# A demodulation's reciprocal root moved from the expert blocks into a recurrence, with three Newton iterations for four

## The chip, the cores and the metric

The kernel runs on 1 core of a Trainium2 chip. The metric is device time in microseconds (us). Two times appear side by side: the span of a profiled execution, from its first to its last instruction, and the times of runs without a profile, which hold a little more than the span. TensorE, VectorE, ScalarE, GpSimd and SyncE are the core's engines; the profile calls them PE (matmul) and PEld (weight load), DVE, ACT, POOL and SP.

## The reference

The input x has 32 batches of 32 tokens with 128 features. Four layers are added to it one after the other.

```
h = tanh(x_t @ Wx + b + h @ Wh)              over 32 tokens;  x = x + h      (layer 0)
the same with other weights, on the new x                     x = x + h      (layer 1)
w = top-2 gate of 4 experts, from means of x over the tokens and a silu of the condition
y = sum_e w_e * mask_e * (gelu(x @ ew1_e + eb1_e) @ ew2_e + eb2_e)
  + gelu(x @ sw1 + sb1) @ sw2 + sb2                           x = x + y      (layer 2)
ys = cond / sqrt(128)
d  = rsqrt((ys*ys) @ (w3*w3) + 1e-8)
x  = x + ((x * ys) @ w3) * d                                                 (layer 3)
```

The change is about d, 32 x 128 numbers that depend on the condition and on w3 alone and are needed by the last layer only.

## The kernel before, in words

Every engine has its own program, written out by hand, and runs it in order; semaphores tie the engines together. All programs walk the same counter of steps, `for s in range(ALL_STEPS)`, and each hangs its work onto steps. x is kept with features on the 128 partitions and tokens times batch along the row (tile xT, then x1T and x2T behind the two recurrences).

**The recurrences.** Step s does token s of recurrence one (TensorE L638 for four tokens' inputs, L644 for the state; ScalarE's tanh L300) and token s - 6 of recurrence two (L655, L661; tanh L304). Every fourth step VectorE adds a piece of four tokens: x1 (`x1_piece`, L418) at steps 3, 7, 11, 15 and on, x2 (`x2_quad`, L427, L431, L433: sum, upper part, remainder) at steps 9, 13 and on. TensorE puts one or two matmuls on constants (`keep_warm`, L604) into each of the first 16 steps.

**The expert blocks.** From step 11 on, `slot(s)` gives every odd step an up projection of a hidden block of 128 rows (`up`, L673 to L675, which waits for x2 pieces) and every even step the down projection of the block three before (`down`, L691 to L693). A product takes three matmuls, because both factors are split into an upper part and a remainder. There are 12 units (an expert and a range of tokens) of four blocks each, 48 blocks, 128 to 512 columns wide. ScalarE makes gelu (L311) and from block 15 on the upper part hid_hi (L316); VectorE makes the remainder hid_lo (`hidden_split`, L450; L446 is the upper part of the early blocks). TensorE's down projection waits for hid_lo. At the end of each unit VectorE weights its result (L479 for units behind the gate, L457 for the shared expert) and GpSimd adds it up (`add_unit`, L263; for units finished ahead of the gate it multiplies by the gate's weight first, L274).

**Expert weights.** They come by DMA from SyncE's queue. At steps 5, 15, 20 and 35 VectorE rounds them to an upper part (`split_weights`, L373, L375), and GpSimd subtracts it (L250, L253).

**The demodulation.** w3 is loaded from GpSimd's queue (L241). At step 8 VectorE makes ys, its squares and those of w3 (`demod_inputs`, L388, L390, L391). At step 10 TensorE multiplies the squares (L750), ahead of that step's other work but behind its recurrence. At step 11 VectorE makes a first guess of the root by a shift and a subtraction on the bits (`demod_guess`, L401, L403, L404), and then the gate's inputs (`gate_inputs`, L381 to L384). At steps 66, 68, 70 and 72 stands one Newton iteration each (`demod_newton`, L408, L409, L410), where every instruction waits for the one before it. The last layer multiplies by the result (L544), having waited for 5 counts of `demod_ready`, one of the guess and four of the iterations.

VectorE's program places all of this in one loop; at a step it does the x1 piece, the x2 piece, the token copies of steps 2 and 4, the one-time work, then splits of weights and hidden blocks, then the unit's end.

Of the kernel before, what the change touches and what calls it, by code (L numbers as in the profile page):

```python
# [47 lines left out]
WARM_STEP = [2] * 2 + [1] * 14  # L48
SMALL_END = FILL0 + 2 * AHEAD + 1
ACT_TOP = 15  # L50


def build(nc, x, cond, wx0, wh0, b0, wx1, wh1, b1, gate_w, gate_b, time_w, time_b,
# [4 lines left out]
    with ctx:  # L58
# [3 lines left out]
        def sem(name):  # L62
            return ctx.enter_context(nc.semaphore(name))
# [82 lines left out]
        demod_in, demod_ps, demod_ready = sem("demod_in"), sem("demod_ps"), sem("demod_ready")  # L146
# [147 lines left out]
        def _(act):  # L294
# [11 lines left out]
            def gelu(k):  # L306
                e, j, _, n = block(k)
                act.wait_ge(hid_mm, k + 1)
                if k >= HB:
                    act.wait_ge(hid_ready, k - HB + 1)  # L310
                nc.scalar.activation(hid[:, k % HB, 0:n], hid_ps[k % HPS][:, 0:n], ACT.Gelu_apprx_tanh,  # L311
                                     bias=bias_col[:, e * NB + j:e * NB + j + 1]).then_inc(hid_act, 1)
                if k >= ACT_TOP:
                    act.wait_ge(hid_act, k + 1)
# [30 lines left out]
        def _(dve):  # L345
# [40 lines left out]
            def demod_inputs():  # L386
                dve.wait_ge(w3_in, 16)
                chained(nc.vector.tensor_scalar(ysT[:], condT, float(D) ** -0.5, None, ALU.mult))  # L388
                y_rep = ysT[:].rearrange("p (t b) -> p t b", t=1).broadcast_to([P, TPT, B])
                nc.vector.tensor_tensor(ys_sq[:], y_rep, y_rep, ALU.mult).then_inc(demod_in, 1)  # L390
                nc.vector.tensor_tensor(w3_sq[:], w3_sb[:], w3_sb[:], ALU.mult).then_inc(demod_in, 1)  # L391
# [6 lines left out]
            def demod_guess():  # L398

                dve.wait_ge(demod_ps, 1)  # L400
                chained(nc.vector.tensor_scalar(s_eps[:], y_ps[1][:, 0:D], EPS, None, ALU.add))  # L401
                half = newton[:, 0, :].bitcast(i32)
                chained(nc.vector.tensor_scalar(half, s_eps[:].bitcast(i32), 1, None, ALU.logical_shift_right))  # L403
                nc.vector.tensor_scalar(demod[:].bitcast(i32), half, -1.0, float(0x5F3759DF), ALU.mult, ALU.add).then_inc(demod_ready, 1)  # L404

            def demod_newton(i):
                dve.wait_ge(demod_ready, i + 1)
                chained(nc.vector.tensor_tensor(newton[:, 0, :], demod[:], demod[:], ALU.mult))  # L408
                chained(nc.vector.scalar_tensor_tensor(newton[:, 1, :], newton[:, 0, :], -0.5, s_eps[:], ALU.mult, ALU.mult))  # L409
                nc.vector.scalar_tensor_tensor(demod[:], newton[:, 1, :], 1.5, demod[:], ALU.add, ALU.mult).then_inc(demod_ready, 1)  # L410
# [126 lines left out]
            def last_layer(g):  # L537
                k0, k1 = GROUPS[g][0:2]
                n = (k1 - k0) * D
                if g == 0:  # L540
                    dve.wait_ge(demod_ready, 5)
                dve.wait_ge(last_ps, 2 * g + 1)
                d_rep = demod[:].rearrange("p (k d) -> p k d", k=1).broadcast_to([P, k1 - k0, D])
                nc.vector.tensor_tensor(o_mm[:, k0:k1, :], rnn_ps[0][:, 0:n].rearrange("p (k d) -> p k d", d=D),  # L544
                                        d_rep, ALU.mult).then_inc(last_mul, 1)
                dve.wait_ge(last_mul, g + 1)
                dve.wait_ge(last_ps, 2 * g + 2)
                for a, b in ((k0, k1),) if g < len(GROUPS) - 1 else ((k, k + 1) for k in range(k0, k1)):
                    nc.vector.tensor_tensor(o_sb[:, a:b, :], rnn_ps[1][:, (a - k0) * D:(b - k0) * D].rearrange("p (k d) -> p k d", d=D),
                                            o_mm[:, a:b, :], ALU.add).then_inc(last_add, 1)  # L550

            for s in range(ALL_STEPS):
                if s < STEPS:
                    if x1_at(s) is not None:
                        x1_piece(x1_at(s))
                    if x2_at(s) is not None:
                        x2_quad(x2_at(s))
                if s == 2:
                    tokens_next()
                if s == 4:  # L560
                    tokens_rest()
                if s == 6:
                    dve.wait_ge(list_ps, 1)
                    nc.vector.tensor_copy(bias_col[:], hid_ps[3][:, 64:64 + NROWS]).then_inc(bias_col_ready, 1)
                if s == 8:
                    demod_inputs()
                if s == 11:
                    demod_guess()
                    gate_inputs()
                if s == 15:  # L570
                    mod_out()
                if s in range(66, 74, 2):
                    demod_newton((s - 66) // 2)
                for e in WEIGHT_ORDER:
                    if SPLIT_STEP[e] == s:
                        split_weights(e)
                if slot(s)[0] is not None:
                    hidden_split(slot(s)[0])
                if unit_end(s) in shared_units:
                    shared_unit(unit_end(s))  # L580
                if unit_end(s) in late_units:
                    late_unit(unit_end(s))
                if s == GATE_STEP - 1:
                    gate_sums()
                if s == GATE_LOGITS + 1:
                    gate_logits()
                if s == GATE_LOGITS + 4:
                    gate_ranks()
                if s == GATE_LOGITS + 7:
                    gate_exp()  # L590
                if s == GATE_LOGITS + 10:
                    gate_weights()
                if s == GATE_SPREAD:
                    dve.wait_ge(wbc_ps, 1)
                    nc.vector.tensor_copy(w_bc[:].rearrange("p e b -> p (e b)"), rnn_ps[1][:, 0:E * B]).then_inc(w_ready, 1)
                for g, (_, _, _, before) in enumerate(GROUPS):
                    if s == (ALL_STEPS - before if g < len(GROUPS) - 1 else ALL_STEPS - 1):
                        last_layer(g)

        @blk.tensor  # L600
        def _(pe):
# [125 lines left out]
            for s in range(ALL_STEPS):  # L727
                if s < T:
                    recurrent_one(s)
                if LAG <= s < STEPS:  # L730
                    recurrent_two(s - LAG)
                if s == 2:
                    tokens_next()
                if s == 4:
                    tokens_rest()
                if s < len(WARM_STEP):
                    if s == SMALL_END:
                        pe.wait_ge(mod_ready, 1)
                    keep_warm(WARM_STEP[s], y_ps[0] if s < SMALL_END else y_ps[1])
                if s == 6:  # L740

                    pe.wait_ge(list_in, 64)
                    nc.tensor.transpose(hid_ps[3][:, 64:64 + NROWS], bias_list[:], ident[0:NROWS, 0:NROWS]).then_inc(list_ps, 1)
                if s == 14:
                    pe.wait_ge(demod_ready, 1)
                    pe.wait_ge(silu_ready, 3)
                    nc.tensor.matmul(y_ps[1][0:B, 0:2 * E], sig[:, 2, :], timew_sb[:], start=True, stop=True).then_inc(mod_ps, 1)
                if s == 10:
                    pe.wait_ge(demod_in, 2)
                    nc.tensor.matmul(y_ps[1][:, 0:D], ys_sq[:].rearrange("p t b -> p (t b)"), w3_sq[:],  # L750
                                     start=True, stop=True).then_inc(demod_ps, 1)
                if s == FILL0:
                    pe.wait_ge(bias_col_ready, 1)
                up_block, down_block = slot(s)
                if up_block is not None:
                    up(up_block)
                if down_block is not None:
                    down(down_block)
                if s == GATE_LOGITS:
                    pe.wait_ge(agg_ready, 3)  # L760
                    for c in range(3):
                        last = nc.tensor.matmul(rnn_ps[0][0:B, 0:E], agg[:, c, :], gatew_sb[:, c, :], start=c == 0, stop=c == 2)
                    last.then_inc(logit_ps, 1)
                if s == GATE_SPREAD:
                    pe.wait_ge(diag_ready, 1)
                    nc.tensor.matmul(rnn_ps[1][:, 0:E * B], ones[:], w_diag[:].rearrange("p e b -> p (e b)"),
                                     start=True, stop=True).then_inc(wbc_ps, 1)
                for g, (_, _, _, before) in enumerate(GROUPS):
                    if s == ALL_STEPS - before:
                        last_layer(g)  # L770
# [25 lines left out]
```

## Time and profile before

| | us |
|---|---|
| median of 3 runs | 113.92 |
| lowest and highest run | 103.92, 114.59 |
| span of the profiled execution | 102.5 |
| the run nearest to this span | 103.92 |
| VectorE busy in the span | 78.1 |
| TensorE busy in the span | 87.4 |
| ScalarE, GpSimd busy | 62.2, 34.3 |
| mean granted TensorE clock | 1.000 |

A share of busy time is a mean over stages with different limits, so the rows below are by stretch. In the timeline a row is a start, a duration, the engine, the line of the kernel and its tiles, and in square brackets the engine's idle time ahead of it with what ended it. "x2" is a count of instructions merged into a row.

### The profile page before, as it was taken

To read this page: it belongs to the slowest core of one execution; us is meant where nothing else is said; L and a number is where in the kernel's file an instruction comes from. 1 tells how busy PE (TensorE), PEld (TensorE's weight loads), DVE (VectorE), ACT (ScalarE), POOL (GpSimd) and SP (SyncE) were. 2 spreads that over 40 slices of the span, in tenths; PEclk is the share of its full clock that TensorE was granted. 3 is DMA by queue.
4 is the path that set the end of the run, shared out by engine and by line. 5 is a ranking of instruction groups with operands and counts; after the bars stand their busy time and mean duration, and the time that the engine had idled before them with its cause. 6 is when DMAs were issued, how large, how long until landed. Compare 5 with 4: busy or idle time off the path is not lost.

```text
span 102.5 us, 1711 instructions
## 1 busy us (share of the span) xinstructions
PE 87.4 (85%) x531; PEld 71.9 (70%) x531; DVE 78.1 (76%) x185; ACT 62.2 (61%) x150; POOL 34.3 (33%) x43
## 2 busy tenths in 40 slices
PE   5978999999986999993599999997697999897820
PEld 2436678889976988771388887884564889797710
DVE  0203686799999969999995888689999868999430
ACT  5032357677773676555538999899296899935000
POOL 4960540055270000794000000597006325672300
PEclk9999999999999999999999999999999999999999
DMA  0586998000000000000000000000000000000221
GB/s 10 157 181 200 247 334 250 1 0 0 3 0 3 6 0 0 0 0 0 0 0 0 0 6 0 0 3 0 0 0 0 0 3 0 6 0 0 75 83 46
DMA packets 6242, 4.14 MB, mean 40 GB/s; under 512 B 511, under 2 KB 5562, under 8 KB 6234
## 3 DMA queue, kind: packets, MB, share of 16 engines
q1 hardware_dynamic: 5910, 3.83, 12.8%
q0 software_dynamic: 192, 0.14, 0.7%
q8 instruction: 4, 0.07, 0.3%
q10 hardware_dynamic: 132, 0.07, 0.2%
q14 instruction: 4, 0.03, 0.1%
HBM read 3.52 MB, written 0.52 MB: 39 GB/s over the span
## 4 chain that ended last, share of the span: by engine, by line
PE 50%; DVE 26%; issue 8%; ACT 4%; SPq 3%; DMA 3%; POOL 1%; POOLq 1%; DVEq 0%
DVE hid_lo L450 9%; PE y_ps L691 6%; PE rnn_ps L644 5%; PE hid_ps L673 5%; PE y_ps L692 5%; PE y_ps L693 5%; PE hid_ps L675 5%; PE hid_ps L674 5%; PE rnn_ps L661 4%; DMA x_tok<-in_x 3%; DVE hid_hi L446 3%; PE y_ps L604 3%; DVE up_hi L373 2%; DVE dn_hi L375 2%; PE rnn_ps L655 2%
## 5 line engine op out<-in xcount | busy, mean ns | idle before, releaser
L450 DVE TENSOR_TENSOR hid_lo<-hid,hid_hi 128x512 fp32r<-128x512 f32 (+5 forms) x48 | 33.2, 707 | 4.9 <-ACT hid_hi L316 3.9
L311 ACT ACTIVATE hid<-hid_ps,bias_col 128x512 f32<-128x512 f32 (+5 forms) x48 | 27.3, 569 | 13.9 <-PE hid_ps L675 12.8
L691 PE MATMUL y_ps<-hid_hi,dn_hi 128*128 128x512 f32 (+5 forms) x48 | 17.8, 370 | 4.3 <-DVE hid_lo L450 4.2
L316 ACT ACTIVATE hid_hi<-hid 128x512 fp32r<-128x512 f32 (+4 forms) x33 | 17.9, 542 | 1.0
L673 PE MATMUL hid_ps<-x_hi,up_hi 128*128 128x512 f32 (+5 forms) x48 | 17.6, 366 | 0.0
L300 ACT ACTIVATE h<-rnn_ps,cond_col 128x32 f32<-128x32 f32 x32 | 9.2, 286 | 12.5 <-PE rnn_ps L644 12.4
L674 PE MATMUL hid_ps<-x_lo,up_hi 128*128 128x512 f32 (+5 forms) x48 | 16.3, 339 | 0.0
L692 PE MATMUL y_ps<-hid_hi,dn_lo 128*128 128x512 f32 (+5 forms) x48 | 16.3, 339 | 0.0
L693 PE MATMUL y_ps<-hid_lo,dn_hi 128*128 128x512 f32 (+5 forms) x48 | 16.2, 338 | 0.0
L675 PE MATMUL hid_ps<-x_hi,up_lo 128*128 128x512 f32 (+5 forms) x48 | 16.2, 338 | 0.0
L250 POOL TENSOR_TENSOR up_lo<-up_raw,up_hi 128x512 fp32r<-128x512 f32 x5 | 7.1, 1430 | 26.9 <-DVE up_hi L373 26.9
L691 PEld LDWEIGHTS y_ps<-hid_hi,dn_hi 128*128 128x128 f32 x48 | 9.1, 189 | 7.4 <-issue 2.7
L263 POOL TENSOR_TENSOR mix<-mix,wy 128x512 f32<-128x512 f32 (+3 forms) x6 | 7.6, 1265 | 14.9 <-DVE wy L479 11.7
L661 PE MATMUL rnn_ps<-h,wh_sb 128*128 128x32 f32 x64 | 11.7, 265 | 0.4 <-ACT h L304 0.4
L644 PEld LDWEIGHTS rnn_ps<-h,wh_sb 128*128 128x128 f32 x64 | 9.8, 190 | 2.7 <-ACT h L300 2.4
L644 PE MATMUL rnn_ps<-h,wh_sb 128*128 128x32 f32 x64 | 11.2, 257 | 0.3 <-ACT h L300 0.3
L604 PE MATMUL y_ps<-warm_src 128*128 128x512 bf16 x27 | 10.2, 442 | 1.1 <-DVE warm_src L346 1.1
L304 ACT ACTIVATE h<-rnn_ps,cond_col 128x32 f32<-128x32 f32 x32 | 9.2, 287 | 3.0 <-PE rnn_ps L661 2.7
L661 PEld LDWEIGHTS rnn_ps<-h,wh_sb 128*128 128x128 f32 x64 | 9.7, 190 | 1.3 <-ACT h L304 1.1
L673 PEld LDWEIGHTS hid_ps<-x_hi,up_hi 128*128 128x128 f32 x48 | 9.1, 189 | 1.2 <-issue 0.2
L674 PEld LDWEIGHTS hid_ps<-x_lo,up_hi 128*128 128x128 f32 x48 | 9.1, 189 | 0.9
L693 PEld LDWEIGHTS y_ps<-hid_lo,dn_hi 128*128 128x128 f32 x48 | 9.0, 188 | 0.9
(125 smaller groups left out, 123.8 us busy)
## 6 DMA issues: line engine op xcount, KB each, us to landing
up_raw<-in_L_cond_ew SPq DMA_DIRECT2D x4, 256.0 KB, 5.7
dn_raw<-in_L_cond_ew SPq DMA_DIRECT2D x4, 256.0 KB, 6.0
x_tok<-in_x SPq DMA_DIRECT2D x4, 112.0 KB, 2.9
out<-o_sb SPq DMA_DIRECT2D x7, 64.0 KB
up_raw<-in_L_cond_sw SPq DMA_DIRECT2D x1, 256.0 KB, 2.7
dn_raw<-in_L_cond_sw SPq DMA_DIRECT2D x1, 256.0 KB, 3.1
wh_sb<-in_L_cond_Wh SPq DMA_DIRECT2D x2, 64.0 KB, 2.6
x_tok<-in_x SPq DMA_DIRECT2D x1, 64.0 KB
```

Source lines behind the costliest of these rows:

```text
L311: nc.scalar.activation(hid[:, k % HB, 0:n], hid_ps[k % HPS][:, 0:n], ACT.Gelu_apprx_tanh, bias=bias_col[:, e * NB + j:e * NB + j + 1]).the ...
L316: nc.scalar.activation(hid_hi[:, k % HB, 0:n], hid[:, k % HB, 0:n], ACT.Identity).then_inc(hid_top_act, 1)
L450: nc.vector.tensor_tensor(hid_lo[:, k % HB, 0:n], hid[:, k % HB, 0:n], hid_hi[:, k % HB, 0:n].bitcast(f32), ALU.subtract).then_inc(hid_rea ...
L604: nc.tensor.matmul(into[:].rearrange("p (r c) -> p r c", c=P), warm_src[:], warm_src[:].rearrange("p (r c) -> p r c", r=1).broadcast_to([P ...
L644: nc.tensor.matmul(rnn_view(0)[:, t % G, :], wh0_sb[:], h1[:, t, :], start=False, stop=True, skip_group_check=True).then_inc(pre1_ready, 1)
L661: nc.tensor.matmul(rnn_view(1)[:, t % G, :], wh1_sb[:], h2[:, t, :], start=False, stop=True, skip_group_check=True).then_inc(pre2_ready, 1)
L673: nc.tensor.matmul(o, up_hi[:, e, w], x2_hi[:, c0:c0 + n], start=True, stop=False)
L674: nc.tensor.matmul(o, up_hi[:, e, w], x2_lo[:, c0:c0 + n], start=False, stop=False)
L675: nc.tensor.matmul(o, up_lo[:, e, w], x2_hi[:, c0:c0 + n], start=False, stop=True).then_inc(hid_mm, 1)
L691: nc.tensor.matmul(o, dn_hi[:, e, j, :], h_hi, start=j == 0, stop=False)
L692: nc.tensor.matmul(o, dn_lo[:, e, j, :], h_hi, start=False, stop=False)
L693: last = nc.tensor.matmul(o, dn_hi[:, e, j, :], h_lo, start=False, stop=j == NB - 1)
```

## The change

The three instructions of the inputs go from step 8 to step 3, the matmul from step 10 to step 6, the guess from step 11 to step 7 (it stays ahead of the gate's inputs, which remain at step 11), and the iterations, now three, to steps 8, 9 and 10. In VectorE's loop they stand behind the x1 and x2 pieces of their step. The last layer waits for a count of 4.

```
+NEWTON = 3
...
                 if g == 0:
-                    dve.wait_ge(demod_ready, 5)
+                    dve.wait_ge(demod_ready, NEWTON + 1)
...
-                if s == 8:
+                if s == 3:
                     demod_inputs()
+                if s == 7:
+                    demod_guess()
+                if s in range(8, 8 + NEWTON):
+                    demod_newton(s - 8)
                 if s == 11:
-                    demod_guess()
                     gate_inputs()
                 if s == 15:
                     mod_out()
-                if s in range(66, 74, 2):
-                    demod_newton((s - 66) // 2)
...
-                if s == 10:
+                if s == 6:
                     pe.wait_ge(demod_in, 2)
                     nc.tensor.matmul(y_ps[1][:, 0:D], ys_sq[:].rearrange("p t b -> p (t b)"), w3_sq[:],
                                      start=True, stop=True).then_inc(demod_ps, 1)
```

## Rows read from the trace of the kernel before

**Rows 1.** Stretches: length, busy PE, PEld, DVE, ACT, POOL; clock, DMA share, GB/s.
```profile
14.10:21.50 7.40, 7.40 (x60) 6.54 (x60) 5.43 (x27) 4.87 (x19) 0.00 (x0) 1.00 0.48 147
21.50:50.90 29.40, 24.60 (x172) 21.87 (x171) 27.68 (x61) 18.34 (x55) 11.15 (x8) 1.00 0.00 1
65.20:79.20 14.00, 11.94 (x50) 8.56 (x48) 12.75 (x22) 10.96 (x18) 7.40 (x7) 1.00 0.00 1
```

**Rows 2.** Waits from 66 to 80 us: sum, times, longest.
```profile
PE y_ps L691 <- DVE hid_lo L450: 2.0, 2, 1.5
```
**Rows 3.** Timeline of VectorE from 67 to 74 us.
```profile
67.46 1.73 DVE L450 TENSOR_TENSOR hid_lo<-hid,hid_hi 128x512 fp32r<-128x512 f32 x1 [0.33 <-issue]
69.11 1.38 DVE L408 TENSOR_TENSOR newton<-demod 128x128 f32<-128x128 f32 x1
...
71.69 0.68 DVE L450 TENSOR_TENSOR hid_lo<-hid,hid_hi 128x512 fp32r<-128x512 f32 x1
72.29 0.28 DVE L408 TENSOR_TENSOR newton<-demod 128x128 f32<-128x128 f32 x1
...
73.14 0.69 DVE L450 TENSOR_TENSOR hid_lo<-hid,hid_hi 128x512 fp32r<-128x512 f32 x1
```
**Rows 4.** Timeline of GpSimd from 20 to 78 us.
```profile
21.56 1.52 POOL L250 TENSOR_TENSOR up_lo<-up_raw,up_hi 128x512 fp32r<-128x512 f32 x1 [7.48 <-DVE up_hi L373]
...
68.72 1.62 POOL L263 TENSOR_TENSOR mix<-mix,y_sb 128x512 f32<-128x512 f32 x1
70.42 0.87 POOL L263 TENSOR_TENSOR mix<-mix,wy 128x320 f32<-128x320 f32 x1
76.93 1.62 POOL L263 TENSOR_TENSOR mix<-mix,wy 128x512 f32<-128x512 f32 x1 [5.64 <-DVE wy L479]
```
**Rows 5.** Timeline of TensorE: first matmul of down blocks 26, 27, 28 and 32.
```profile
68.07 0.39 PE L691 MATMUL y_ps<-hid_hi,dn_hi 128*128 128x512 f32 x1
...
69.46 0.40 PE L691 MATMUL y_ps<-hid_hi,dn_hi 128*128 128x512 f32 x1
...
72.52 0.47 PE L691 MATMUL y_ps<-hid_hi,dn_hi 128*128 128x512 f32 x1 [1.50 <-DVE hid_lo L450]
...
79.24 0.47 PE L691 MATMUL y_ps<-hid_hi,dn_hi 128*128 128x512 f32 x1
```
**Rows 6.** Timeline of ScalarE: the upper part of hidden block 28.
```profile
67.60 0.63 ACT L316 ACTIVATE hid_hi<-hid 128x512 fp32r<-128x512 f32 x1
```
**Rows 7.** Timeline of VectorE from 8.4 to 20.7 us, amid the recurrences.
```profile
10.37 0.69 DVE L362 COPY xT<-hid_ps 128x512 f32<-128x512 f32 x1 [0.93 <-PE hid_ps L625]
...
14.16 0.17 DVE L388 TENSOR_SCALAR ysT<-cond_col 128x32 f32<-128x32 f32 x1
...
15.02 0.29 DVE L427 TENSOR_TENSOR x2T<-x1T,h 128x128 f32<-128x128 f32 x1 [0.17 <-ACT h L304]
...
15.61 0.29 DVE L433 TENSOR_TENSOR x_lo<-x2T,x_hi 128x128 fp32r<-128x128 f32 x1
...
16.82 0.28 DVE L401 TENSOR_SCALAR s_eps<-y_ps 128x128 f32<-128x128 f32 x1
...
17.54 0.17 DVE L381 TENSOR_SCALAR sig<-sig 128x32 f32<-128x32 f32 x1
...
20.61 0.29 DVE L418 TENSOR_TENSOR x1T<-xT,h 128x128 f32<-128x128 f32 x1 [0.51 <-ACT h L300]
```
**Rows 8.** The tile of w3: its DMA's issue, and its landing.
```profile
L241 POOL DMA_DIRECT2D w_sb<-in_L_cond_weight x1: 571/571/571, 3.8 to 3.8; - x1
...
DMA to landing us min/median/max: 2.8/2.8/2.8
```
**Rows 9.** Timeline of TensorE from 13 to 32 us.
```profile
15.72 0.38 PE L750 MATMUL y_ps<-w_sq,ys_sq 128*128 128x128 f32 x2
...
16.34 0.41 PE L673 MATMUL hid_ps<-x_hi,up_hi 128*128 128x128 f32 x1
...
18.93 0.47 PE L655 MATMUL rnn_ps<-x1T,wx_sb 128*128 128x128 f32 x2
```

## The prediction

> **What bounds the kernel now.** I read the busy time by stretch first. Between 65.2 and 79.2 us, amid the expert blocks, TensorE works 11.94 of 14.00 us and VectorE 12.75; from 21.5 to 50.9 VectorE works 27.68 of 29.40; from 14.1 to 21.5 TensorE works all of the 7.40 us, VectorE 5.43, and GpSimd nothing [rows 1]. So the four Newton iterations sit in a stretch where VectorE is the fuller engine, and are to go into one where TensorE is.
>
> Next the waits of the late stretch: TensorE's down projection waits for VectorE's hid_lo for 2.0 us, 1.5 of it in one piece [rows 2]. The order of VectorE's work there says why: between two splits of hidden blocks (L450) stand the three instructions of an iteration. A plain iteration takes 73.14 - 72.29 = 0.85 us from its first instruction to the next split. The first one takes 71.69 - 69.11 = 2.58; its L408 lasted 1.38 us against 0.28 in the next iteration [rows 3]. GpSimd's addition from 68.72 to 70.34 lies over it, and another follows to 71.29 [rows 4]; L408 ended at 70.49, 0.15 us after the addition beside it. The two engines exclude each other there.
>
> TensorE shows the price. One 512-wide up and one down block together take 1.39 us when nothing waits (68.07 to 69.46). From the down block at 69.46 five such pairs would lead to 69.46 + 5 x 1.39 = 76.41; the trace reaches that block at 79.24 [rows 5]. So 2.83 us are lost in the stretch.
>
> **Part 1: the iterations leave steps 66 to 72.** VectorE loses 2.58 + 3 x 0.85 = 5.13 us. Not all of it is TensorE's gain, so I retime the splits with what remains. I number hidden blocks as the code does (block 28 is the split that now starts at 71.69).
> - Split 28 may start at 69.11, where L408 stood; its hid_hi has been there since 67.60 + 0.63 = 68.23 [rows 6]. GpSimd's addition to 70.34 is in front of it. A split alone takes 0.68. The blocked L408, 0.28 long, ended 0.15 after the addition's recorded end, so it started 0.13 before it; split 28 then ends at 70.34 - 0.13 + 0.68 = 70.89 instead of 72.37. Down block 28 followed its split by 0.15 (72.52), so it starts at 71.04. This is 0.19 later than the undisturbed pace, 69.46 + 1.39 = 70.85.
> - Split 29 issues at about 70.81. The next addition (0.87) has waited for split 28 and is ahead of it: 70.85 + 0.87 - 0.13 + 0.68 = 72.27. Down block 29 comes at 71.04 + 1.47 = 72.51 (I give the first pair after a wait 0.08 more), and its split is seen at 72.42.
> - Split 30 ends at 72.9, the weighted unit (L479, about as long as a split) at 73.6, split 31 at 74.3. The 512-wide addition that stood at 76.93 follows that unit and delays split 32 to about 75.9. TensorE wants blocks 30, 31 and 32 at 73.9, 75.3 and 76.7: all are there.
>
> TensorE reaches block 32 at 71.04 + 1.47 + 3 x 1.39 = 76.68 instead of 79.24: **2.56 us gained**. ScalarE starts each block only when TensorE's up block is done and has as many of them, so it moves along. Behind 79.24 GpSimd's additions are released by units that move with TensorE, so I let the rest shift whole.
>
> At this place a rule of the Trainium skill stands against part of the gain. The page "SBUF — State Buffer", section "SBUF: two separate sides", says that VectorE and GpSimd take their shared port pair as an exclusive lock, held for a whole instruction. Read strictly, split 28 would start only at 70.34 and end at 71.02, and the gain would be 2.43; the rows' overlap of 0.13 says 2.56. By both, the first stall does not vanish wholly.
>
> **Part 2: one iteration less.** It gains nothing more in the late stretch, which all four leave. Early it makes 3 x 0.85 = 2.55 us of 3.40. The last layer waits for a count of 4 instead of 5 and finds it long reached.
>
> **Part 3: inputs and matmul earlier.** The three instructions of demod_inputs go from step 8 to step 3, where VectorE sits idle 0.93 us ahead of the token copy at 10.37. They took 15.02 - 0.17 - 14.16 = 0.69 [rows 7], so they fit and cost nothing. If w3 were not in SBUF by then, the copy and the first weight split would queue behind the wait. It was issued at 3.8 on GpSimd's queue in 0.57, and landing takes 2.8 us [rows 8]; even counted from the issue's end it is there at 7.2, 2.2 us ahead of the hole at 9.4. The matmul L750 takes TensorE at most 0.38 us [rows 9], now in step 6 instead of 10: steps 7 to 10 come up to that much later, step 11 at its old time.
>
> **Part 4: guess and iterations at steps 7 to 10.** VectorE's order becomes: x1 of step 7, guess, iteration, x2 of step 9 (three instructions), two iterations, x1 of step 11. GpSimd is idle for the 7.48 us ahead of 21.56 [rows 4], so nothing here is stretched.
> - The guess takes 17.54 - 16.82 = 0.72, from 14.16 (where demod_inputs stood) to 14.88; I add 0.1 for the waits inside the chain; iteration 1 ends at 15.84. The x2 work, which started at 15.02, starts 0.82 late.
> - Its last instruction L433 ends at 15.61 + 0.29 + 0.82 = 16.72 [rows 7]. TensorE's first up block waits for it, and started at 16.34 [rows 9]. With the 0.15 from a VectorE end to TensorE it now starts at 16.87: **0.53 us lost**, because the recurrence's step 12 stands behind it in TensorE's order.
> - Two iterations follow: 16.64 + 1.7 + 0.1 = 18.44 for x1 of step 11. Recurrence two uses that at 18.93 [rows 9], which is now 19.46: no wait.
> - Over 14.1 to 21.5 VectorE was idle 7.40 - 5.43 = 1.97 us [rows 1]; 2.55 of iterations come and 0.69 of inputs go, so 1.86 more work just fits. x1 of step 15 waited 0.51 for a tanh [rows 7]; that tanh comes 0.53 later, and VectorE is ready for it: 20.61 becomes 21.14.
>
> From there to 50.9 VectorE is busy almost without a gap [rows 1], so a start 0.53 late stays 0.53 late. Bounds of this cost: 0, if TensorE reaches the up block later anyhow; 0.82, if all lateness of the x2 work goes through; 2.65, if no idle piece can be used.
>
> **Sum.** 0.53 - 2.56 = -2.03 us on a span of 102.5, so 100.5. The lowest run shown, 103.92, lies 1.4 above the span and is the one it belongs to: 103.92 - 2.03 = **101.9 us**, 1.95% less. The other two runs shown, and so the median of 113.92, lie 10 us above; no view of this profile holds those 10 us, so a median of the changed kernel may stand at that level too, at 113.92 - 2.03 = 111.9.
>
> **Rivals.**
> - **The early cost is hidden.** If a tanh or the warm matmuls hold TensorE at the up block anyway, the 0.53 vanishes: 103.92 - 2.56 = 101.4. For it: L433's end is only 0.38 past TensorE's old start. Against it: TensorE is busy all of 14.1 to 21.5, so any wait adds up.
> - **The lock keeps the late stall.** Without Newton the splits themselves, 0.68 long, meet the additions. If each addition falls on a split with TensorE close behind it, only the 1.48 us of block 28 are won: 103.92 - 1.48 + 0.53 = 103.0. For it: the split at 67.46 lasted 1.73 with no Newton around it [rows 3]. Against: in my retiming the splits behind 28 are 0.1 to 1.0 us ahead of TensorE.
> - **Slower: x2 waits amid the recurrence.** VectorE takes its queue in order, so iterations 2 and 3 also delay x1 of step 11 and the first split and x2 of step 13. If the idle pieces before 20.61 can't absorb them, because each is a wait for a tanh that itself comes later, all 2.65 go into the recurrence: 103.92 + 2.65 - 2.56 = 104.0, and with a late gain of only 1.48, 105.1. It decides from the point at which x1 of step 15 starts after 20.61 + 2.56 = 23.2.
> - **The change does not do what it says**: the moved work would still have to run between splits. The diff leaves no iteration there, so I give this no chance of its own.
>
> **Chances and range.** Forecast 0.62, hidden cost 0.13, lock 0.15, slower 0.10. Two per cent is about what a measurement of this kernel can tell from no change, here 2.08 us, and the forecast lies on that line: I put 0.30 of its 0.62 beyond it and all of the hidden case; of the slower case 0.05 is slower by over 2%. Faster 0.43, same 0.52, slower 0.05. At the level of the profile the range is 101.0 to 104.0: the forecast and the hidden case within 0.4, and the lock and half of the slower case above. With the upper level of the runs shown it reaches, by the lock case there, to 113.92 - 0.95 = 113.0, and I give it so, because a range without that level could miss with no step wrong.
>
> **What would show it.** Right: no L408 after 20 us; the splits of blocks 28 to 31 start 0.6 to 1.5 apart; TensorE's waits for L450 in the late stretch under 0.5 us in sum; the time from down block 27 to down block 32 at 7.2 instead of 9.8; the first up block waiting for L433 until about 16.9. Wrong: L433 of step 9 done before 16.3 (hidden cost); splits of 1.2 us or more with TensorE waiting behind them (lock); x1 of step 15 after 23 (slower); or a new wait for w3 at step 3.

## The result and the profile after

The median of the changed kernel is **106.59 us** (four runs: 106.89, 107.31, 106.28, 105.78), that of the kernel before, now with a fourth run of 104.31, 109.12 (103.92 to 114.59). The ratio is 1.0238 [1.0136, 1.034]; it sets the four runs after against the two runs before of about 104 us. One thing is needed to read these numbers: in most executions of either kernel the clock granted to TensorE falls to half for a stretch, and a run with such a fall stands 2 to 10 us above one without. The four runs after have a mean granted clock of 0.915 to 0.941; the profiled execution before had 1.000. So the ratio compares unlike with like, and most of what follows takes it apart. I call a run held when its mean granted clock is 0.99 or more.

The page of the profiled execution after (106.89 us, span 105.0) shows it in the 40 slices:

```profile
span 105.0 us, 1708 instructions
...
PE   5989999999978999999985999999999999897830
...
PEclk9999999999996555555999999999999999999998
```

From the thirteenth slice to the nineteenth the granted clock is about half, while TensorE is full. The stretches after, in the columns of [rows 1], give the edges of the fall:

```profile
14.10:21.50 7.40, 7.38 (x56) 6.05 (x56) 6.70 (x32) 4.78 (x19) 0.00 (x0) 1.00 0.50 155
...
32.49:49.55 17.06, 17.06 (x69) 16.70 (x69) 10.72 (x27) 7.60 (x22) 2.31 (x2) 0.50 0.00 1
...
68.00:82.00 14.00, 14.00 (x63) 11.30 (x62) 11.63 (x15) 13.17 (x21) 8.09 (x7) 1.00 0.00 1
```

For 17.06 us TensorE ran at 1.2 GHz instead of 2.4, busy all the time. Outside of that the two edits are seen as forecast: in the early stretch VectorE is up from 5.43 to 6.70 us, in the late stretch TensorE now works all 14.00 us where it worked 11.94 [rows 1]. The timeline of TensorE after, cut to the places that count (first up block; the wait of step 26, ahead of an input of recurrence two; down blocks 27, 28 and 32):

```profile
16.87 0.30 PE L677 MATMUL hid_ps<-x_hi,up_hi 128*128 128x128 f32 x1
...
31.97 0.46 PE L659 MATMUL rnn_ps<-x1T,wx_sb 128*128 128x128 f32 x2 [1.25 <-DVE x1T L421]
...
75.08 0.39 PE L695 MATMUL y_ps<-hid_hi,dn_hi 128*128 128x512 f32 x1
...
76.47 0.39 PE L695 MATMUL y_ps<-hid_hi,dn_hi 128*128 128x512 f32 x1
...
82.04 0.39 PE L695 MATMUL y_ps<-hid_hi,dn_hi 128*128 128x512 f32 x1
```

The wait of step 26 before:

```profile
31.57 0.46 PE L655 MATMUL rnn_ps<-x1T,wx_sb 128*128 128x128 f32 x2 [1.26 <-DVE x1T L418]
```

Instruction by instruction against before: 16.87 for 16.34 [rows 9] is +0.53; 31.97 for 31.57 is +0.40; down block 27 at 75.08 for 69.46 [rows 5] is +5.62; down block 32 at 82.04 for 79.24 is +2.80; the span is longer by 2.55. So 5.2 us come between 32 and 75 us, where the edit changed nothing, and 2.82 are won in the late stretch.

VectorE's early timeline after:

```profile
9.36 0.17 DVE L391 TENSOR_SCALAR ysT<-cond_col 128x32 f32<-128x32 f32 x1
...
10.37 0.69 DVE L365 COPY xT<-hid_ps 128x512 f32<-128x512 f32 x1 [0.31 <-PE hid_ps L629]
...
14.15 0.28 DVE L404 TENSOR_SCALAR s_eps<-y_ps 128x128 f32<-128x128 f32 x1
...
15.64 0.29 DVE L413 SCALAR_TENSOR_TENSOR demod<-newton,demod 128x128 f32<-128x128 f32 x1
15.85 0.28 DVE L430 TENSOR_TENSOR x2T<-x1T,h 128x128 f32<-128x128 f32 x1
...
16.43 0.29 DVE L436 TENSOR_TENSOR x_lo<-x2T,x_hi 128x128 fp32r<-128x128 f32 x1
16.64 0.28 DVE L411 TENSOR_TENSOR newton<-demod 128x128 f32<-128x128 f32 x1
...
18.47 0.28 DVE L421 TENSOR_TENSOR x1T<-xT,h 128x128 f32<-128x128 f32 x1
...
21.02 0.29 DVE L421 TENSOR_TENSOR x1T<-xT,h 128x128 f32<-128x128 f32 x1
```

The inputs fill the hole ahead of 10.37 (idle there 0.93 before [rows 7], 0.31 now), w3 was there, and the copy starts at the same time as before.

### The profile page after: what moved, and what is told of

The parts are those of the page before. It is cut to its first block, busy times and chain, and to the rows that moved or that the text cites. A ratio compares the mean times of both kernels' runs of the same rounds, so it can differ in the third digit from the quotient of the medians.

```text
span 105.0 us, 1708 instructions
## 1 busy us (share of the span) xinstructions
PE 94.6 (90%) x531; PEld 80.3 (76%) x531; DVE 76.8 (73%) x182; ACT 62.8 (60%) x150; POOL 35.1 (33%) x43
## 4 chain that ended last, share of the span: by engine, by line
PE 66%; DVE 15%; issue 4%; SPq 3%; DMA 3%; ACT 2%; POOL 1%; POOLq 1%; DVEq 0%
PE y_ps L695 8%; PE hid_ps L677 8%; PE hid_ps L678 7%; PE hid_ps L679 7%; PE y_ps L696 7%; PE y_ps L697 7%; PE rnn_ps L665 6%; PE rnn_ps L648 5%; DMA x_tok<-in_x 3%; DVE hid_lo L453 3%; DVE hid_hi L449 3%; PE y_ps L608 2%; PE rnn_ps L659 2%; DVE dn_hi L378 2%; DVE up_hi L376 2%
## 5 line engine op out<-in xcount | busy, mean ns | idle before, releaser
L453 DVE TENSOR_TENSOR hid_lo<-hid,hid_hi 128x512 fp32r<-128x512 f32 (+5 forms) x48 | 34.2, 727 | 5.8 <-ACT hid_hi L319 4.9
L695 PE MATMUL y_ps<-hid_hi,dn_hi 128*128 128x512 f32 (+5 forms) x48 | 18.7, 389 | 0.7 <-DVE hid_lo L453 0.7
L677 PE MATMUL hid_ps<-x_hi,up_hi 128*128 128x512 f32 (+5 forms) x48 | 18.7, 390 | 0.0
L303 ACT ACTIVATE h<-rnn_ps,cond_col 128x32 f32<-128x32 f32 x32 | 9.1, 285 | 14.0 <-PE rnn_ps L648 13.7
L678 PE MATMUL hid_ps<-x_lo,up_hi 128*128 128x512 f32 (+5 forms) x48 | 17.2, 359 | 0.0
L679 PE MATMUL hid_ps<-x_hi,up_lo 128*128 128x512 f32 (+5 forms) x48 | 17.2, 359 | 0.0
L696 PE MATMUL y_ps<-hid_hi,dn_lo 128*128 128x512 f32 (+5 forms) x48 | 17.1, 357 | 0.0
L665 PE MATMUL rnn_ps<-h,wh_sb 128*128 128x32 f32 x64 | 13.5, 296 | 0.0
L648 PEld LDWEIGHTS rnn_ps<-h,wh_sb 128*128 128x128 f32 x64 | 11.1, 212 | 2.6 <-ACT h L303 2.4
L665 PEld LDWEIGHTS rnn_ps<-h,wh_sb 128*128 128x128 f32 x64 | 12.4, 234 | 0.5
L648 PE MATMUL rnn_ps<-h,wh_sb 128*128 128x32 f32 x64 | 11.8, 268 | 0.3 <-ACT h L303 0.3
L697 PEld LDWEIGHTS y_ps<-hid_lo,dn_hi 128*128 128x128 f32 x48 | 9.9, 206 | 0.9
L696 PEld LDWEIGHTS y_ps<-hid_hi,dn_lo 128*128 128x128 f32 x48 | 9.9, 207 | 0.8
```

The source lines that it names most:

```text
L453: nc.vector.tensor_tensor(hid_lo[:, k % HB, 0:n], hid[:, k % HB, 0:n], hid_hi[:, k % HB, 0:n].bitcast(f32), ALU.subtract).then_inc(hid_rea ...
L648: nc.tensor.matmul(rnn_view(0)[:, t % G, :], wh0_sb[:], h1[:, t, :], start=False, stop=True, skip_group_check=True).then_inc(pre1_ready, 1)
L665: nc.tensor.matmul(rnn_view(1)[:, t % G, :], wh1_sb[:], h2[:, t, :], start=False, stop=True, skip_group_check=True).then_inc(pre2_ready, 1)
L677: nc.tensor.matmul(o, up_hi[:, e, w], x2_hi[:, c0:c0 + n], start=True, stop=False)
L678: nc.tensor.matmul(o, up_hi[:, e, w], x2_lo[:, c0:c0 + n], start=False, stop=False)
L679: nc.tensor.matmul(o, up_lo[:, e, w], x2_hi[:, c0:c0 + n], start=False, stop=True).then_inc(hid_mm, 1)
```

## The experiments

Three pairs of theories were tried. Of the clock: **A**, the falls belong to this program with or without the edit; **B**, the edit brings them. Of what brings them: **W** (a wait of TensorE inside the recurrence) and **T** (the small matmuls of the recurrence's steps). Of the early cost: **E1**, it comes from the x2 work standing behind an iteration; **E2**, VectorE is simply full until 21 us. The kernels stand in three groups of four; each kernel ran six times, and each group has eleven runs of the kernel before on the same chip. The times:

| kernel | runs, us | held |
|---|---|---|
| before, beside group 1 | 104.35 to 109.85, median 108.79 | 3 of 11 |
| before_again | 104.25, 104.37, 106.37, 109.41, 109.77, 109.95 | 2 of 6 |
| after_again | 101.58, 106.22, 106.57, 107.19, 107.22, 107.39 | 1 of 6 |
| no_iterations | 101.77, 101.78, 106.77, 107.28, 110.99, 111.17 | 2 of 6 |
| early_and_late | 104.45, 104.54, 104.57, 109.25, 109.97, 113.66 | 3 of 6 |
| before, beside group 2 | 104.16 to 113.46, median 109.62 | 2 of 11 |
| before_hold | 105.14 to 105.44, median 105.26 | 6 of 6 |
| after_hold | 102.61 to 103.04, median 102.88 | 6 of 6 |
| x2_first | 102.08, 106.34, 106.82, 107.05, 107.61, 111.16 | 1 of 6 |
| two_early | 105.84, 106.35, 106.95, 107.17, 107.19, 108.40 | 0 of 6 |
| before, beside group 3 | 104.09 to 114.83, median 108.69 | 5 of 11 |
| after_waits | 101.61, 101.68, 101.71, 107.45, 107.58, 109.05 | 3 of 6 |
| after_thin | 102.03 to 102.52, median 102.31 | 6 of 6 |
| after_wait26 | 101.74, 101.74, 101.82, 101.84, 103.81, 109.74 | 4 of 6 |
| after_to26 | 102.08, 102.29, 102.33, 102.41, 104.31, 104.47 | 4 of 6 |

### Do the falls come with the edit?

**before_again** and **after_again** are the two kernels unchanged.

> The kernel before, unchanged, to see its granted clock in each run. Theory A (the fall of the clock depends on when TensorE's waits of 1.3 us at 30 us and 1.8 us at 46 us come, and is not brought by the edit): some runs with a mean clock of 0.99 or more at 103.9 to 104.4 us, others with 0.85 to 0.95 at 106 to 115. Theory B (the edit brings the fall): nearly all runs at 0.99 or more and 104; the two at 114 seen before were something else.

> The changed kernel, unchanged, for the same. Theory A: some of the runs keep a clock of 0.99 or more and take 101.2 to 102.0 us (the 103.92 of before, plus 0.4 in the recurrences, less 2.8 amid the expert blocks). Theory B: every run falls, with 0.91 to 0.95 and 105.5 to 107.5, as the four runs so far.

The kernel before has falls in four runs of six, and in eight of the eleven beside it; the kernel after has a run without one, at 101.58. Theory B falls. Against the five held runs before of the same group (104.25 to 104.58, median 104.37) that run is 2.79 lower. The stretches of the profiled after_again, whose run had 106.22, show the fall once more:

```profile
28.00:33.20 5.20, 3.95 (x36) 3.87 (x35) 4.99 (x13) 2.91 (x11) 2.49 (x2) 1.00 0.00 2
33.20:46.85 13.65, 13.65 (x57) 13.57 (x57) 8.07 (x23) 6.37 (x19) 0.34 (x1) 0.50 0.00 1
```

It starts 0.7 us later than in the first profile and lasts 13.65 us instead of 17.06: the fall's length differs between executions of one kernel.

**no_iterations** is the kernel before with its four late iterations left out: the reciprocal root is the first guess.

```
-                    dve.wait_ge(demod_ready, 5)
+                    dve.wait_ge(demod_ready, 1)
...
-                if s in range(66, 74, 2):
-                    demod_newton((s - 66) // 2)
```

> The kernel before without its four iterations (it leaves them out: the root is the first guess), all else where it was. Both theories: the late stretch gives 2.6 to 2.9 us, so 101.0 to 101.5 us where the clock holds, and the recurrences start the first up block at 16.34 as before. Theory A: falls as often as the kernel before. Theory B: does not fall.

Its held runs (101.77 and 101.78) stand 2.6 below the held runs before (104.37): 0.9743 [0.9715, 0.9772]. That is 0.3 above the 101.5 expected at most; the late gain of this kernel is smaller than that of the changed one, as the part on the prediction shows. The profiled one had a fall, and an earlier and longer one than after:

```profile
20.00:24.34 4.34, 4.19 (x37) 4.03 (x37) 3.75 (x9) 2.94 (x12) 2.57 (x2) 1.00 0.00 0
24.34:51.65 27.31, 27.31 (x121) 27.14 (x121) 16.72 (x45) 12.66 (x39) 3.36 (x4) 0.50 0.01 1
```

TensorE worked 4.19 of the 4.34 us ahead of the fall and all of the 27.31 us in it. A fall of this length costs 111.17 - 101.77 = 9.4 us. This kernel does nothing early that the kernel before does not, so a fall needs no early iterations.

**early_and_late** is the kernel after with four more iterations at steps 66 to 72: the early cost without the late gain.

```
-                    dve.wait_ge(demod_ready, NEWTON + 1)
+                    dve.wait_ge(demod_ready, NEWTON + 5)
...
+                if s in range(66, 74, 2):
+                    demod_newton(NEWTON + (s - 66) // 2)
```

> The changed kernel with four more iterations at steps 66 to 72, as they stood (seven in all). Both theories: first up block at 16.87, down block 28 waiting 1.5 us again; 104.2 to 104.6 us where the clock holds. Theory A: falls as often as the changed kernel and the kernel before. Theory B: every run falls, at 107 to 110 us.

Its held runs and those before are alike: 1.0007 [0.9984, 1.0029]. Its trace, held throughout, shows where the early cost goes. The token copy of VectorE, and down blocks 27 and 28 of TensorE:

```profile
10.66 0.69 DVE L365 COPY xT<-hid_ps 128x512 f32<-128x512 f32 x1 [0.31 <-PE hid_ps L631]
...
70.14 0.39 PE L697 MATMUL y_ps<-hid_hi,dn_hi 128*128 128x512 f32 x1
72.89 0.47 PE L697 MATMUL y_ps<-hid_hi,dn_hi 128*128 128x512 f32 x1 [1.20 <-DVE hid_lo L453]
```

The whole of this execution lies 0.29 later in its span than the profiled one before (the copy at 10.66 for 10.37 [rows 7]), and this has to be taken off first. Then down block 27 is 0.39 late (70.14 for 69.46 [rows 5]), block 28 only 0.08 (72.89 for 72.52), because TensorE's stall there is 1.20 instead of 1.50, and the last matmul 0.06 (98.04 for 97.69). So the early cost reaches the expert blocks whole, and the late stall, which this kernel still has, swallows most of it: the equal times do not say that the early cost is nothing. VectorE's timeline has the late stall back:

```profile
68.44 1.38 DVE L411 TENSOR_TENSOR newton<-demod 128x128 f32<-128x128 f32 x1
69.85 1.35 DVE L412 SCALAR_TENSOR_TENSOR newton<-newton,s_eps 128x128 f32<-128x128 f32 x1
71.23 0.92 DVE L413 SCALAR_TENSOR_TENSOR demod<-newton,demod 128x128 f32<-128x128 f32 x1
72.07 0.68 DVE L453 TENSOR_TENSOR hid_lo<-hid,hid_hi 128x512 fp32r<-128x512 f32 x1
```

The first iteration takes 72.07 - 68.44 = 3.63 us, each of its three instructions stretched.

### The edit with the clock held

**before_hold** and **after_hold** are the two kernels with extra matmuls on constants in TensorE's order: one in each of steps 16 to 37, four in step 26, six in step 42, five ahead of the gate's matmul. They are 36 in all, where the expectation counted 33. They write banks that are free there, and nothing reads them.

```
+                if 16 <= s < STEPS:
...
+                    keep_warm(4 if s == 26 else 1, y_ps[0] if s < 18 or 27 <= s < 34 else y_ps[1])
+                if s == 42:
+                    keep_warm(6, y_ps[1])
                 if LAG <= s < STEPS:
                     recurrent_two(s - LAG)
...
                 if s == GATE_LOGITS:
+                    pe.wait_ge(tanh2_done, T)
+                    keep_warm(5, rnn_ps[1])
                     pe.wait_ge(agg_ready, 3)
```

> The kernel before with more matmuls on constants, into banks that are free then: one in each of steps 16 to 37, four in step 26, where TensorE waits 1.3 us, six in step 42 and five in step 43, where it waits 1.8 and 1.2 us. If the falls of the clock come from TensorE's thin and waiting work between 20 and 50 us (theory A), all runs show 0.98 or more and agree within 1 us, at 104.5 to 108 us (33 matmuls of 0.22 us are 7 us, of which 4.3 lie in waits). If they come from elsewhere, some runs still show 0.87 to 0.95.

> The changed kernel with the same matmuls. Theory A: all runs at a clock of 0.98 or more, and 2.0 to 2.9 us below the kernel before with these matmuls, for then the clock no longer decides between the two. Theory B (the edit brings the falls, by the time that it shifts the recurrences): runs with 0.91 to 0.95 remain.

All twelve runs are held, and the edit gives 105.26 - 102.88 = **2.38 us**; the quotient of the medians is 0.977. The late stretch, by windows of equal length, first before_hold:

```profile
65.00:79.00 14.00, 12.03 (x52) 9.04 (x51) 12.27 (x23) 11.40 (x19) 6.67 (x7) 1.00 0.00 1
```

and after_hold:

```profile
65.00:79.00 14.00, 14.00 (x62) 11.46 (x63) 11.46 (x15) 13.13 (x21) 8.10 (x7) 1.00 0.01 2
```

The last matmul of after_hold starts 2.57 earlier than that of before_hold (96.34 for 98.91; its trace lies 0.05 earlier as a whole, the token copy at 10.59 for 10.64): 0.36 later at 49 us, and 2.82 won between down blocks 27 and 32 (9.79 us in the one, 6.97 in the other).

### The early cost

**x2_first** runs the iterations at steps 9, 10 and 12 instead of 8, 9 and 10, so that the x2 work of step 9 has none ahead of it. **two_early** runs two of them at 9 and 10 and the third at step 46.

```
-                if s in range(8, 8 + NEWTON):
-                    demod_newton(s - 8)
+                if s in (9, 10, 12):
+                    demod_newton((9, 10, 12).index(s))
```

> The changed kernel with its iterations at steps 9, 10 and 12, behind the x2 work of step 9 (in the diff the first is ahead of it). Theory E1, the prediction's step (the cost in the recurrences is the first up block's wait for x2): up block at 16.35, x1 of step 15 at 20.6 to 20.7, 0.4 us gained on the changed kernel. Theory E2 (VectorE is simply full until 21 us): up block at 16.35 too, but x1 of step 15 at 20.9 to 21.1 and nothing gained. The clock falls in some runs, as in all kernels of this family.

> Two iterations at steps 9 and 10, the third at step 46, where VectorE waits 1.0 us for ScalarE with GpSimd idle. E1 and E2 agree: x1 of step 15 at 20.6 to 20.7 and the late stretch as in the changed kernel, so 101.1 to 101.3 us where the clock holds, 0.3 to 0.4 below the changed kernel's 101.58.

VectorE in x2_first; this execution lies 0.16 later in its span than those before and after (the token copy at 10.53 for 10.37):

```profile
15.40 0.29 DVE L430 TENSOR_TENSOR x2T<-x1T,h 128x128 f32<-128x128 f32 x1 [0.28 <-ACT h L307]
...
15.99 0.29 DVE L436 TENSOR_TENSOR x_lo<-x2T,x_hi 128x128 fp32r<-128x128 f32 x1
...
21.27 0.28 DVE L421 TENSOR_TENSOR x1T<-xT,h 128x128 f32<-128x128 f32 x1
```

Less the 0.16, the x2 work is 0.61 earlier than after, and x1 of step 15 is at 21.11 none the less: 0.50 past before's 20.61 [rows 7], with no idle time of note ahead of it. Theory E2 holds: the three iterations fill VectorE until 21 us, in either order. In one point both theories missed: the first up block, forecast at 16.35, starts at 16.71, 0.21 past before's 16.34 when the 0.16 is taken off, though no iteration stands ahead of its x2 work. That work waits here for a tanh (0.28 above), and x1 of step 7 is already 0.22 late in the changed kernel (13.22 for 13.00); the moved matmul of step 6 may be the reason, which no run took apart. The one held run, 102.08, is no better than after's 101.58. In two_early:

```profile
21.00 0.29 DVE L421 TENSOR_TENSOR x1T<-xT,h 128x128 f32<-128x128 f32 x1 [0.47 <-ACT h L303]
...
26.87 0.29 DVE L421 TENSOR_TENSOR x1T<-xT,h 128x128 f32<-128x128 f32 x1 [0.29 <-issue]
```

This execution lies 0.18 later in its span. With one iteration less, x1 of step 15 waits for a tanh again and is 0.21 late instead of 0.41, but four steps on an idle piece that no recorded wait explains brings the next one to 26.87 for 26.51 after, 0.18 more even when the shift is taken off. All six of its runs had a fall, so its end time can't be compared: inconclusive beyond the trace.

### What holds the clock?

The last group takes the extra matmuls of after_hold apart, on the changed kernel. **after_waits** has them only in the three waits (four in step 26, six in step 42, five ahead of the gate's matmul); **after_wait26** only the four of step 26; **after_thin** only one in each of steps 16 to 37; **after_to26** one in each of steps 16 to 25 and four in step 26. The first condition below is that of after_wait26, the second that of after_thin.

```
+                if 26 <= s < 27:
...
+                    keep_warm(4 if s == 26 else 1, y_ps[0] if s < 18 or 27 <= s < 34 else y_ps[1])
...
+                if 16 <= s < STEPS:
...
+                    keep_warm(1 if s == 26 else 1, y_ps[0] if s < 18 or 27 <= s < 34 else y_ps[1])
```

> The changed kernel with extra matmuls on constants in its waits alone: four in step 26 (the wait of 1.3 us at 30 to 32 us), six in step 42, five ahead of the gate's matmul. Theory W (an idle TensorE inside the recurrence brings the clock down): all six runs at 101.5 to 102.6 us, clock 0.99 or more. Theory T (the thin matmuls of steps 16 to 37 bring it down, wait or no wait): falls as in the unchanged kernels, most runs at 106 to 108 us, clock 0.91 to 0.95.

> The changed kernel with four extra matmuls on constants in step 26 alone. Theory W: most runs at 101.5 to 102.3 us with the clock at 0.99 or more, unless the waits of steps 42 and 43 then bring a fall. Theory T: falls from 24 us on as in the unchanged kernels, 106 to 108 us.

> The changed kernel with one extra matmul on constants in each of steps 16 to 37 and nothing more in its waits. Theory T: all six runs at 102 to 103 us, clock 0.99 or more. Theory W: the wait at step 26 is nearly as long as ever, so falls stay, most runs at 106 to 108 us, clock 0.91 to 0.95.

> The changed kernel with one extra matmul on constants in each of steps 16 to 25 and four in step 26, none later. If what matters lies ahead of 32 us, where every fall seen began: all six runs at 101.5 to 102.6 us, clock 0.99 or more, so less than the 102.88 of the hold over all steps. If the later thin steps bring falls of their own once the earlier ones are covered: falls that begin at 35 us or later, runs at 104 to 107 us.

after_waits, held in its profiled run, by stretches:

```profile
20.50:30.00 9.50, 9.35 (x82) 9.18 (x81) 9.14 (x23) 6.97 (x25) 4.74 (x4) 1.00 0.00 1
30.00:33.00 3.00, 2.61 (x19) 1.91 (x19) 2.90 (x9) 1.36 (x5) 0.74 (x1) 1.00 0.01 3
```

and after_thin:

```profile
20.50:30.00 9.50, 9.48 (x82) 9.12 (x83) 9.14 (x23) 6.70 (x23) 4.77 (x4) 1.00 0.00 1
30.00:33.00 3.00, 3.00 (x26) 2.72 (x26) 2.90 (x9) 2.18 (x8) 0.70 (x1) 1.00 0.01 3
```

Work in the waits is not enough: three of six runs of after_waits fell, and two of six of after_wait26, though the 1.25 us of idle time at 31 us is down to at most 0.39 in the profiled run of after_waits. One matmul more per step is enough, six of six. The test is not clean on one side, because these matmuls also delay TensorE until the wait at step 26 is gone (3.00 of 3.00 busy). What is shown is that theory W does not suffice, and that theory T's remedy does; whether filled waits make falls rarer, six runs each do not settle. In after_to26 two runs have a mean clock of 0.961, so the steps behind 26 may count too; where those two falls began was not recorded.

The held runs of after_waits and after_wait26 carry no work that delays anything, so they measure the edit once more: 0.9747 [0.9723, 0.9771] and 0.9756 [0.9733, 0.978] of the held runs before, 2.7 and 2.6 us less.

**after_thin beats both kernels**: 102.31 us in the median, where after has 106.6 to 106.9 and before 107.9 to 109.6. It pays 0.6 us against the held runs of after_again and after_waits (101.6 to 101.7) and has no run above 102.52.

## Why the prediction was wrong in its sum, and what held of its parts

**The step that failed is the sum.** It put -2.03 us on the span of one execution whose clock had held, took 103.92 as the level that belongs to it, and let the two runs 10 us above stand as a level of their own without a cause. The cause is the clock. Runs of the same kernel at 113.46 to 114.83 have a mean granted clock of 0.868 to 0.874, and the longest fall profiled (no_iterations, 27.31 us at 1.2 GHz) costs 9.4 us; the two runs of the prediction's table themselves left no profile, so for them this is inferred. A rival was missing, with this place and price: a fall of the clock amid the recurrence, 5.2 us in the profile after. It decided the measurement, and by it the profile of one held execution was the wrong base for a median. The chance for slower, 0.05, had no part for it. The range's upper end, 113.0, was carried over from those two runs, so that 106.59 lies below it is luck and no working.

**Late gain, 2.56 forecast, 2.82 measured** (as much with the clock held in both). Down block 27 to 32 takes 6.96 us (7.2 forecast, 9.78 before [rows 5]): five pairs at 1.39 and no stall whatever. The forecast left 0.19 + 0.08 for a first stall at block 28. That retiming is borne out where no iteration stands early or late, in no_iterations, whose clock was back at full speed here. Its down blocks 27 to 29 and 32:

```profile
79.03 0.39 PE L689 MATMUL y_ps<-hid_hi,dn_hi 128*128 128x512 f32 x1
...
80.63 0.47 PE L689 MATMUL y_ps<-hid_hi,dn_hi 128*128 128x512 f32 x1
...
82.09 0.39 PE L689 MATMUL y_ps<-hid_hi,dn_hi 128*128 128x512 f32 x1
...
86.27 0.39 PE L689 MATMUL y_ps<-hid_hi,dn_hi 128*128 128x512 f32 x1
```

Block 28 is 0.21 behind the pace of 1.39, block 29 another 0.07, and the stretch takes 7.24, a gain of 2.54. In the changed kernel this stall is not there, as VectorE and GpSimd meet in another order. VectorE after, in the late stretch:

```profile
72.70 0.75 DVE L453 TENSOR_TENSOR hid_lo<-hid,hid_hi 128x512 fp32r<-128x512 f32 x1
73.98 1.17 DVE L453 TENSOR_TENSOR hid_lo<-hid,hid_hi 128x512 fp32r<-128x512 f32 x1 [0.53 <-ACT hid_hi L319]
75.37 2.76 DVE L453 TENSOR_TENSOR hid_lo<-hid,hid_hi 128x512 fp32r<-128x512 f32 x2 [0.22 <-ACT hid_hi L319]
```

and GpSimd:

```profile
72.98 1.62 POOL L277 TENSOR_TENSOR y_sb<-y_sb,w_bc 128x512 f32<-128x512 f32 x1
74.68 1.61 POOL L266 TENSOR_TENSOR mix<-mix,y_sb 128x512 f32<-128x512 f32 x1
76.37 1.21 POOL L266 TENSOR_TENSOR mix<-mix,wy 128x320 f32<-128x320 f32 x1
```

The split of block 27 went 0.28 ahead of GpSimd's product and took 0.75; before, it started 0.11 behind it and took 1.73 [rows 3], the product being

```profile
67.35 1.29 POOL L274 TENSOR_TENSOR y_sb<-y_sb,w_bc 128x512 f32<-128x512 f32 x1
```

So block 28 met the product, not the addition behind it, and was ready at 75.15, 1.32 ahead of its down block. In the held trace of after_wait26 the same order stands, and blocks 27 to 32 take 6.97. The order turns with an idle piece of VectorE ahead of that split, 0.33 long before, which no wait explains [rows 3]: it stands in every trace without early iterations (before_again, before_hold and no_iterations have 0.31) and in none with them, early_and_late among these. Why it goes is not shown, and the prediction did not see it, so the 0.26 above the forecast were luck.

**The lock's price was right.** Split 28 ends at 75.15 and takes 0.68 alone, so it began at 74.47, 0.13 before the product's recorded end at 74.60; the pair of splits ends at 78.13, again 0.68 behind a point 0.13 before the addition's end at 77.58. The Trainium skill's exclusive lock ("SBUF — State Buffer", section "SBUF: two separate sides") agrees in kind; read strictly it would have both splits end 0.13 later than these rows show. The rival "The lock keeps the late stall" falls: splits of 1.2 us and more are there, but TensorE does not wait behind them (blocks 27 to 32 keep the pace of 1.39, where [rows 2] had waits of 2.0).

**Early cost, 0.53 forecast.** The first up block at 16.87 and iterations to 18.47 came out as worked out (16.87 and 18.44); x1 of step 15 started at 21.02 (21.14). So it is 0.41 late where 0.53 was forecast, and from there the lateness stays: 0.40 at 31.97, 0.39 at down block 27 of early_and_late. The claim that a late start stays late holds from 21 us on, and the term is 0.13 too large. Of the 1.86 us that were to fit into VectorE's idle pieces 1.27 did so by 21.5 us (busy 6.70 for 5.43). "The early cost is hidden" falls, since TensorE does start 0.53 late. "Slower: x2 waits amid the recurrence" falls by its own point: 21.02, not 23.2.

**One iteration less** was to gain nothing more in the late stretch. No run had four iterations early, so this term was not measured. That no_iterations, with none at all, is no faster when held (101.77) than after_again (101.58) fits the two sizes above, which nearly cancel: it saves the early 0.40 and has the 0.28 of the stall that the changed kernel lacks.

**Net, -2.03 forecast.** With like against like it is -2.38 (after_hold against before_hold), -2.6 and -2.7 (after_wait26, after_waits) and -2.79 (one held run of after_again): the mechanism of the edit was right, the late gain 0.26 too small and the early cost 0.13 too large. Whether the edit changes how often the clock falls is **not settled**. Unchanged, before was held in 14 of 43 runs (in the four first ones by their time) and after in 1 of 10; if after had before's share, 14 of 43, one or none of ten would come up about one time in nine by chance. no_iterations (2 of 6) and early_and_late (3 of 6) don't separate it further.

## What to carry to other kernels

When the few runs at hand lie on two levels, find what parts the levels before adding a term to one of them: the granted clock of each run is the first place to look, and a profile of one execution shows only one level. To weigh an edit of 2 us beside a clock that takes 5, hold the clock in both kernels (here one matmul on constants per step) and compare these; the held version may also be the better kernel. Before a late difference is read off two traces, take off how much later the one lies as a whole, by an instruction ahead of the edit: here 0.29 of 0.35 us. Work moved to where an engine has idle pieces is not free even if their sum would hold it: here 2.55 us of iterations put x1 of step 15 back by 0.4 to 0.5 us, in both orders tried.

## What the runs showed of the hardware

The clock can fall while TensorE is not waiting: in no_iterations it fell after 4.19 busy us of 4.34, on the recurrence's own matmuls, and it stayed at 1.2 GHz for 27.31 us in which TensorE was busy throughout. The other profiled falls began 0.5 to 1.6 us behind the wait of about 1.25 us at step 26 and lasted 13.7 to 17.1 us. Which execution falls is not set by the program: the same kernel gave runs from 104.1 to 114.8. In the three kernels with a matmul on constants in each of steps 16 to 37 (after_thin, and before_hold and after_hold, which have more) the clock held in 18 runs of 18, at 0.6 us (after_thin) to 1.3 (after_hold, against 101.58); what about these matmuls does it was not tried apart.

The Trainium skill ("TensorE: Matmul & The Clock Gate", section "HAM oscillation — how this bites in real kernels") lays such falls to stretches in which TensorE idles. The rows of no_iterations differ, with 4.19 of 4.34 us busy ahead of the fall, and three runs of after_waits fell although its waits were filled; here matmuls put between the recurrence's own kept the clock up.
